# Rotary rotation of Q and K: two half-swapping DMAs and a VectorE addition in place of two TensorE products

## The diff under test

The two products per unit on TensorE go, and with them the third bank's part in the rotation. GpSimd's queue copies the two halves of a unit's bf16 copy crosswise into a second buffer (two DMAs of 64 partitions by 1 KB, SBUF to SBUF). VectorE multiplies that by a sin table whose first half is negated, multiplies the copy by cos in place, and adds the two. The exponential and elu + 1 then read the bf16 sum in SBUF. The bf16 copies have three buffers, the swapped halves two. A DMA of unit r waits for the copy of unit r and for elu + 1 of unit r - 2. Everything behind the rotation comes one unit later (LAG 23, offsets of the key transposes, one more turn of the loop that leads into the output projection), and that loop no longer has special cases for the third bank.

```diff
-LAG = 22
+LAG = 23
...
-        qb = [b16(TMP + 3072 + 1024 * n, 512) for n in range(2)]
-        qc, qs = b16(TMP + 5120, 512), b16(TMP + 6144, 512)
-        ex = b16(TMP + 7168, 512)
+        qb = [b16(TMP + 3072 + 1024 * n, 512) for n in range(3)]
+        qw = [b16(TMP + 6144 + 1024 * n, 512) for n in range(2)]
...
+            for r in range(NU):                                     # GpSimd, behind the loads of x
+                pool.wait_ge(a_qb, r + 1)
+                after(pool, a_fin, r - 1)
+                pool.dma_start(out=qw[r % 2][0:64], in_=qb[r % 3][64:128]).then_inc(swap[r % 2], 16)
+                pool.dma_start(out=qw[r % 2][64:128], in_=qb[r % 3][0:64]).then_inc(swap[r % 2], 16)
...
-            def rot(r):                                             # TensorE
-                pe.wait_ge(a_cs, r + 1)
-                after(pe, a_fin, r)
-                pe.matmul(bank(2), ident, qc, start=True, stop=False)
-                pe.matmul(bank(2), perm, qs, start=False, stop=True).then_inc(a_rot, 1)
...
-                unit_mms(r, 8, 14)
-                if r >= 1:
-                    rot(r - 1)
-                unit_mms(r, 14, 16).then_inc(a_p, 1)
+                unit_mms(r, 8, 16).then_inc(a_p, 1)
...
-            rot(NU - 1)
-            oc_next = 0
-            for n in range(7):
+            for n in range(8):
...
             def copy_qb(r):                                         # ScalarE
                 act.wait_ge(a_p, r + 1)
-                after(act, a_cs, r - 1)
-                act.copy(qb[r % 2], bank(r % 2)).then_inc(a_qb, 1)
+                after(act, a_fin, r - 2)
+                act.copy(qb[r % 3], bank(r % 2)).then_inc(a_qb, 1)
 
             def exp_r(r):
                 act.wait_ge(a_rot, r + 1)
-                after(act, a_fin, r)
-                act.activation(ex, bank(2), AF.Exp).then_inc(a_exp, 1)
+                act.activation(qw[r % 2], qb[r % 3], AF.Exp).then_inc(a_exp, 1)
...
-                if 2 <= r <= NU + 1:
-                    exp_r(r - 2)
+                if 3 <= r <= NU + 2:
+                    exp_r(r - 3)
...
-            def cos_sin(r):                                         # VectorE
+            def rotate(r):
...
-                dve.wait_ge(a_qb, r + 1)
-                after(dve, a_rot, r)
-                dve.tensor_tensor(qc, qb[r % 2], cos_t[:, 512 * tb:512 * tb + 512], OP.mult)
-                dve.tensor_tensor(qs, qb[r % 2], sin_t[:, 512 * tb:512 * tb + 512], OP.mult).then_inc(a_cs, 1)
+                dve.wait_ge(swap[r % 2], 32 * (r // 2 + 1))
+                c, w = qb[r % 3], qw[r % 2]
+                dve.tensor_tensor(w, w, sin_t[:, 512 * tb:512 * tb + 512], OP.mult)
+                dve.tensor_tensor(c, c, cos_t[:, 512 * tb:512 * tb + 512], OP.mult).then_inc(a_mul, 1)
+                dve.wait_ge(a_mul, r + 1)
+                dve.tensor_tensor(c, c, w, OP.add).then_inc(a_rot, 1)
 
             def clip(r):
+                w = qw[r % 2]
                 dve.wait_ge(a_exp, r + 1)
-                dve.tensor_scalar(ex, ex, 1.0, None, OP.min).then_inc(a_min, 1)
+                dve.tensor_scalar(w, w, 1.0, None, OP.min).then_inc(a_min, 1)
...
-                dve.scalar_tensor_tensor(dst, bank(2), 1.0, ex, OP.add, OP.max).then_inc(a_fin, 1)
+                dve.scalar_tensor_tensor(dst, qb[r % 3], 1.0, qw[r % 2], OP.add, OP.max).then_inc(a_fin, 1)
...
-                if 1 <= r <= NU:
-                    cos_sin(r - 1)
+                if 3 <= r <= NU + 2:
+                    clip(r - 3)
+                    elu1(r - 3)
                 if 2 <= r <= NU + 1:
-                    clip(r - 2)
-                    elu1(r - 2)
+                    rotate(r - 2)
...
-    sin = np.ascontiguousarray(np.sin(emb).T).astype(BF)
+    sin = np.ascontiguousarray(np.sin(emb).T)
+    sin[:64] *= -1.0
+    sin = sin.astype(BF)
```

More of the change, by code:

```diff
@@ L291, in build_nc @@
         a_pv, a_v = sem("a_pv"), sem("a_v")
-        a_p, a_qb, a_cs, a_rot = sem("a_p"), sem("a_qb"), sem("a_cs"), sem("a_rot")
+        a_p, a_qb, a_mul, a_rot = sem("a_p"), sem("a_qb"), sem("a_mul"), sem("a_rot")
+        swap = [sem(f"swap{n}") for n in range(2)]
         a_exp, a_min, a_fin = sem("a_exp"), sem("a_min"), sem("a_fin")
@@ L561, in _ @@
                     state(j)
-                if (r - 21) % 4 == 0 and r >= 21:
-                    k_tokens((r - 21) // 4)
+                if (r - 22) % 4 == 0 and r >= 22:
+                    k_tokens((r - 22) // 4)
                 if r == NU - 1:
                     k_tokens(15)
-                unit_mms(r, 8, 14)
-                if r >= 1:
-                    rot(r - 1)
-                unit_mms(r, 14, 16).then_inc(a_p, 1)
+                unit_mms(r, 8, 16).then_inc(a_p, 1)
             def wo_mm(i, oc, b, u):
@@ L574, in wo_mm @@
                                  wo_t[:, oc, 512 * b:512 * b + 512], start=(oc == 0), stop=(oc == 15))
-            rot(NU - 1)
-            oc_next = 0
-            for n in range(7):
+            for n in range(8):
                 j = NU + n - LAG
                 num_den(j - 1)
-                if n < 6:
+                if n < 7:
                     scores(j)
@@ L586, in _ @@
                     pe.wait_ge(t_ke, 16)
[L587 to L592, removed]
+                for oc in range(2 * n, 2 * n + 2):
                     pe.wait_ge(r_act, PC.cast[("wo", 2 * oc + 1)])
-                    for b in ([0, 1, 3] if n == 0 else range(4)):
+                    for b in range(4):
                         mm = wo_mm(0, oc, b, b)
@@ L597, in _ @@
                             mm.then_inc(b_u, 1)
-                oc_next += 2
             def t2(i, banks):
@@ L765, in recip @@
                 act.activation(rc, rc, AF.Exp, scale=-1.0).then_inc(t_x, 1)
-            for r in range(NU + 7):
+            for r in range(NU + 8):
                 if 1 <= r <= NU:
                     copy_qb(r - 1)
-                if 2 <= r <= NU + 1:
-                    exp_r(r - 2)
+                if 3 <= r <= NU + 2:
+                    exp_r(r - 3)
                 if r - LAG >= 1:
@@ L1000, in _ @@
                     state_copy(j)
-                if (r - 21) % 4 == 0 and 21 <= r <= 77:
-                    k_tokens((r - 21) // 4)
+                if (r - 22) % 4 == 0 and 22 <= r <= 78:
+                    k_tokens((r - 22) // 4)
                 if r == NU - 1:
```

## The computation

```python
h = layernorm(x)
q, k, v = h @ Wq.T, h @ Wk.T, h @ Wv.T            # 16, 4 and 4 heads of 128
q = q * cos + rotate_half(q) * sin                # rotate_half(a) = concat(-a[64:], a[:64]) over the channels
k = k * cos + rotate_half(k) * sin
qf, kf = elu(q) + 1, elu(k) + 1
# causal linear attention, token by token
state += kf[:, None] * v[None, :];  z += kf
out = (qf @ state) / (qf @ z + 1e-6)
x = x + layernorm(out @ Wo.T)
# feed-forward network with ternary weights: clip(round(w / mean|w|), -1, 1)
h = layernorm(x)
x = x + layernorm((sigmoid(h @ Q(w1).T) * (h @ Q(w2).T)) @ Q(w3).T)
```

## The kernel as it stood

| | before |
|---|---|
| time, median of 3 | 2629.3 us (2628.13 to 2630.32) |
| profiled execution, its own time | 2632.74 us |
| its span, slowest core | 2631.2 us (all cores 2617.9 to 2631.2) |
| TensorE products busy | 2536.3 us (96%) |
| VectorE, ScalarE busy | 1046.9 us (40%), 1188.8 us (45%) |
| GpSimd busy | 74.9 us (3%) |
| DMA moved | 452.14 MB, mean 172 GB/s |
| chain that ended last | PE 87%, DMA 6%, ACT 3%, DVE 3% |

### One profiled run, no edit

How to read it: one execution, slowest core, us unless ns; L and a number is a source line. 1 busy time by engine, 2 the same in 40 slices (tenths; PEclk the granted TensorE clock), 3 DMA queues, 4 the chain that set the end, 5 groups by cost and what they waited for, 6 DMA issues and landing times.

```text
span 2631.2 us, 33392 instructions; the slowest of 8 cores (2617.9 to 2631.2 us)
## 1 busy us (share of the span) xinstructions
PE 2536.3 (96%) x12180; PEld 1164.8 (44%) x12180; DVE 1046.9 (40%) x1387; ACT 1188.8 (45%) x1378; POOL 74.9 (3%) x115
## 2 busy tenths in 40 slices
PE   4799999989999999999999999999999999999998
PEld 2444444434444444444444444444444444444443
DVE  5467788656664434343333333333211111111111
ACT  4656777866544333333566566665430111111111
POOL 0000000000000000000000000000000000000000
PEclk9899999999999999999999999999999999999999
DMA  8799888677645666665445455454413212332320
GB/s 271 242 251 259 256 260 267 221 224 248 212 150 174 224 200 205 222 194 179 160 164 192 148 185 175 157 187 160 136 64 136 91 54 88 108 108 92 108 64 33
DMA packets 82128, 452.14 MB, mean 172 GB/s; under 512 B 9136, under 2 KB 9264, under 8 KB 48304
## 3 DMA queue, kind: packets, MB, share of 16 engines
q1 hardware_dynamic: 66240, 359.82, 43.4%
q0 software_dynamic: 15728, 90.18, 10.0%
HBM read 393.35 MB, written 56.62 MB: 171 GB/s over the span
## 4 chain that ended last, share of the span: by engine, by line
PE 87%; DMA 6%; ACT 3%; DVE 3%; issue 2%; ACTq 0%; SPq 0%; DVEq 0%; POOLq 0%; POOL 0%
PE psb L657 23%; PE psa L657 23%; PE psb L663 12%; PE psa L663 12%; PE psa L487 7%; PE psa L573 4%; DMA arena<-w1s 3%; PE psb L573 2%; PE psa L472 1%; DMA arena<-wv 1%; DMA arena<-w2s 1%; PE psb L452 1%; DVE arena L925 1%; DMA arena<-wqk 1%; PE psa L494 1%
## 5 line engine op out<-in xcount | busy, mean ns | idle before, releaser
L657 PE MATMUL psa<-arena 128*128 128x512 bf16 x2816 | 616.8, 380 | 0.0
L657 PE MATMUL psb<-arena 128*128 128x512 bf16 x2816 | 615.3, 379 | 0.0
L657 PEld LDWEIGHTS psa<-arena 128*128 128x128 bf16 x2816 | 276.1, 98 | 332.7 <-issue 2.0
L657 PEld LDWEIGHTS psb<-arena 128*128 128x128 bf16 x2816 | 275.3, 98 | 332.1
L832 ACT ACTIVATE arena<-arena 128x2048 bf16<-128x2048 f32 x132 | 263.6, 1997 | 283.6 <-DVE arena L1078 283.6
L1087 DVE TENSOR_TENSOR arena<-psb,arena 128x512 bf16<-128x512 f32 x176 | 121.1, 689 | 606.1 <-PE psb L657 603.6
L925 DVE BATCH_NORM_STATS2 arena<-arena 128x6 f32<-128x512 f32 x256 | 164.7, 681 | 492.9 <-ACT arena L882 472.8
L829 ACT ACTIVATE arena<-arena 128x2048 bf16<-128x2048 f32 (+1 forms) x132 | 263.7, 1998 | 128.5 <-PE psa L657 77.3
L487 PE MATMUL psa<-arena 128*128 128x512 bf16 x1280 | 310.8, 381 | 0.0
L663 PE MATMUL psb<-arena 128*128 128x512 fp8e4 x1408 | 305.2, 379 | 0.0
L663 PE MATMUL psa<-arena 128*128 128x512 fp8e4 x1408 | 305.2, 379 | 0.0
(11 more groups left out here) (98 smaller groups left out, 1616.2 us busy)
## 6 DMA issues: line engine op xcount, KB each, us to landing
arena<-w3s SPq DMA_DIRECT2D x88, 1024.0 KB, 6.7
arena<-w1s SPq DMA_DIRECT2D x88, 512.0 KB, 6.4
arena<-w2s SPq DMA_DIRECT2D x88, 512.0 KB, 5.9
arena<-w1s SPq DMA_DIRECT2D x44, 1024.0 KB, 6.5
arena<-w2s SPq DMA_DIRECT2D x44, 1024.0 KB, 6.9
arena<-x POOLq DMA_DIRECT2D x32, 1024.0 KB, 8.7
hids<-arena POOLq DMA_DIRECT2D x44, 512.0 KB, 6.9
arena<-wqk SPq DMA_DIRECT2D x40, 512.0 KB, 6.1
```

Source lines behind the costliest of these rows:

```text
L657: mm = pe.matmul(bank(4 * k + tb), qst[s % 3][:, 128 * d:128 * d + 128], q_all[:, d, 512 * tb:512 * tb + 512], start=(d == 0), stop=(d == 15))
```

## Expected

TensorE, VectorE and the DMA engines were all taken to stand near their limits; early units +8 us, middle 0 to +5, last -5 and the extra turn 2 summed to about +6 us: 2635 us, range 2608 to 2660.

## Measured

Run time went up by 1.9%.

| | before | after |
|---|---|---|
| time, median | 2628.72 us (2628.06 to 2630.32) | 2679.83 us |
| ratio of the times | | 1.019, 95% interval 1.0176 to 1.0205 |
| profiled execution: span, slowest core | 2631.2 us | 2677.3 us |

Slower by 51 us. 2635 us was predicted, and 2660 us was the upper end of the range, so the time lies 20 us above it. Slower had the best of the three chances, 0.44, and faster 0.37: the direction came true, but a forecast of +6 us in a range from -21 to +31 us hardly committed to it.

What follows compares the result with a forecast made beforehand.

Steps and rivals of the forecast that it cites:

- The 46 middle units: Units with attention chunks running: a TensorE limit traded for a DMA and VectorE limit at about the same pace, 0 to +5 us.
- some 5 us, as long as a unit: Time a swap's DMA may take in the same traffic, from pieces landing 5.9 us and x 9.0 us after issue.
- About 20 early units: First projection units, taken as bound by the DMA queue: they pay an estimated 0.4 us each for swaps, +8 us.
- The price of the swaps' traffic: Small DMAs of 128 KB a unit: estimated 0.4 us each by bytes and small packets, charged to the early units.
- The last 12 units: End of the projection units, taken as bound by TensorE alone: they win 0.4 us each, -5 us.
- The extra turn at the end: One more turn of the loop after the last units, costing some 2 us.
- The other side, 2604 us: Strongest way to end not slower: swaps land within 3 to 4 us, DMA has room, TensorE keeps 0.4 to 0.6 us in most units.
- the 32 to 50 us that TensorE was to give back: TensorE in the units: 160 products removed, 32 us, plus up to 20.0 us of waiting for elu + 1; at best 50 us.

## Review

### Why the prediction was wrong on the size

The main cause of the 51 us: the rotation of a unit waits for two small DMAs, the swap of its halves, each of which lands 4.4 us after its issue among the traffic of the weights, and since they may only start when elu + 1 of the unit two earlier has freed their buffer, landing and VectorE's work stand in one loop. VectorE stood idle for swaps in 41 of the 80 units, 79.3 us together. Without these DMAs, with the same instructions on all the computing engines, the kernel took 2637.3 us, 1.0006 times the kernel before (0.9992 to 1.0021); with them 1.019 times.

- **"The 46 middle units trade a TensorE limit for a DMA and VectorE limit at about the same pace, 0 to +5 us."** This is the step that failed: it set the landing of a swap beside the time of a unit, took the two to fit, and did not follow the buffer round. The middle units (24 to 69 of the 80, with an attention chunk in each) went from 5.36 to 6.00 us each, +29 us. The landing was guessed well, "some 5 us, as long as a unit": in these units the later half landed 5.2 us after the first one's issue. But that is one part of a loop. GpSimd issued 0.55 us after the release of the buffer, the rotation started 0.1 us after the landing, and from there rotation, VectorE's other work and elu + 1 took 5.1 us (all medians of these units on core 5). Added up, that is some 11 us for two units, 5.5 us a unit when every landing is an ordinary one, and a unit had taken 5.36 us. A third buffer alone brought the kernel from 1.019 to 1.0092 times the kernel before.
- **About 20 early units, bound by the DMA queue, pay 0.4 us each, +8 us.** Mis-sized, and for the wrong reason: units 2 to 23 paid 0.71 us each (4.22 to 4.93), +16 us, and by waiting, not by bytes. With copies of the same size and number that nobody waited for, and no swaps, they took 4.05 us, as with no such DMAs at all.
- **The price of the swaps' traffic, 0.4 us a unit.** The size was right and the place was not, so this was luck in part: it was charged to the early units, where the traffic cost nothing, and it fell on the middle ones, which the copies that nobody waited for put from 5.40 us (no swaps, no copies) to 5.75 us. GpSimd's queue took 11.1% of 2677.3 us in place of 10.0% of 2631.2 us of the 16 DMA engines, 34 us for 80 units, 0.43 us each.
- **"The last 12 units win 0.4 us each, -5 us."** They took 5.04 us in place of 5.08, and 4.94 us without the swaps. What held them then stays open.
- **"The extra turn at the end costs some 2 us."** From the last unit product's start to the feed-forward's first it was 262.8 us in place of 262.1.
- **The other side, 2604 us, if swaps land within 3 to 4 us and the DMA engines have room.** With the loaded pieces for the absolute sums cut to a quarter during the units, each half of a swap landed in 2.1 us and the DMA engines were half idle; still the change was no gain, 0.9924 times the kernel before with whole pieces, against 0.9914 for the kernel before with its pieces cut likewise. So the 32 to 50 us that TensorE was to give back did not show: VectorE, with the addition, was busy 90% of the middle units, and TensorE, at 94% there, waited for it. With the swaps taken out as well, the kernel took 2599.5 us, or 0.9852, some 13 us under the kernel before with the pieces cut (another chip, and the intervals of the two ratios overlap a little).

In parts of the kernel before's time the loss of 1.9% divides so: nothing is gained by the two products less (1.0006 when the swaps are left out); the swaps' traffic costs 0.5% (1.0053 when nobody waits for it), and ScalarE's waits for weights rise with it, from 44.9 to 62.6 us; a further 0.4% would be waiting for swaps that remains with a third buffer (1.0092); and 1.0% is the loop through two buffers, which the third one cuts. The shares of traffic and of the remaining wait are less certain than the rest: the intervals are 0.5 to 0.6% wide, those of 1.0053 and 1.0092 overlap, so that the 0.4% may be nothing, and the copies that nobody waited for are not issued at the same moments as the swaps. Nor is the clock parted from the waits: from 230 to 480 us the granted clock was 0.95 in the changed kernel and 0.99 before, that is, TensorE, which idled 48 of these 250 us, was for a tenth of them at 1.2 in place of 2.4 GHz. Without the swaps it was 0.98. So a part of the loss that is put down to waiting may be the lower clock that the waiting brought with it.

That the latency comes from the other traffic, and is no property of such a copy, is shown by the 2.1 us with the pieces for the absolute sums cut to a quarter, against 4.4 us with whole ones. The Trainium skill, "DMA: Bandwidth & Descriptors", section "Anatomy of one DMA — SWDGE (gpsimd) path", gives about 2.0 us fixed and the bytes at 436 GB/s; an estimate by that page of the Trainium skill is 2.2 us for 64 KB. The run with the cut pieces bears it out with 2.1 us, and the traffic of whole pieces doubles it. The Trainium skill, "DMA: Bandwidth & Descriptors", section "Rules for kernel authors", says that DMAs issued from different engines share the same 16 DMA engines. The copies that nobody waited for agree, for from GpSimd's queue they delayed the middle units, whose pieces come by SyncE's queue, by 0.35 us each.

### What to carry to other kernels

Before a DMA replaces work inside a pipelined loop, follow its buffer once round: release, issue, landing under the traffic of that stage, use, release; divide by the number of buffers and compare that, not the landing alone, with the time of a turn. Here a third buffer took about half of the loss away, and not all of it. Work taken from the engine at its limit is worth only the distance to the next limit; here the runs without swaps point to the load of weights (DMA engines 86% busy) and, with that cut, to VectorE (91%). A landing time is read from rows of the same stage: it went from 2.1 to 4.4 us between DMA engines 51% and 83% busy.

### What the runs showed that was not expected

- The DMA engines' busy share fell when the loop slowed (0.89 to 0.83 over 230 to 480 us) and rose again to 0.90 when the same traffic was not waited for: a share under the highest seen doesn't say that the DMAs were harmless.
- The early units, at a DMA share of 0.93 with or without the copies, moved 284 GB/s with the copies that nobody waited for and 270 without from 130 to 230 us (both without swaps), in the same 4.05 us a unit: a share of 0.93 was not yet the end there.
- VectorE's addition on 128 x 512 bf16 took 425 ns, as its products do (422 and 418), and elu + 1 from bf16 in SBUF 692 ns, as from float32 in PSUM (691): reading from SBUF saved nothing.
